# Attention's exponentials over a ring of three PSUM banks: two banks per instruction, then one

**Trace summary.** One profiled execution on the slowest core, in us unless ns is written; L12 is line 12 of the kernel. 1 busy time (PEld: TensorE's weight loads), 2 busy tenths in 40 slices (PEclk: granted clock), 3 DMA queues, 4 the chain that ended last, 5 costly groups with the idle time before them and its releaser, 6 DMA issues. The chain is left out here.

```text
span 1790.8 us, 35905 instructions
## 1 busy us (share of the span) xinstructions
PE 1403.8 (78%) x9802; PEld 779.2 (44%) x9802; DVE 1333.2 (74%) x2924; ACT 1016.3 (57%) x1944; POOL 689.6 (39%) x1118
## 2 busy tenths in 40 slices
PE   6588799999999999999956739999715442699991
PEld 2288133333333333333335627777512332577771
DVE  6601799998999999999725548877576888697774
ACT  2300388888888888888824434566542332356661
POOL 2400444444444444444300561166600046505653
PEclk8689699999999999999967758999957665799996
DMA  6974254444444455444444213487320001327764
GB/s 124 185 182 111 73 123 119 117 118 114 117 117 119 120 122 120 116 118 116 104 124 113 75 46 108 118 234 226 104 94 6 1 24 33 117 55 220 232 184 150
DMA packets 338667, 210.34 MB, mean 117 GB/s; under 512 B 125119, under 2 KB 294724, under 8 KB 338532
## 3 DMA queue, kind: packets, MB, share of 16 engines
q1 hardware_dynamic: 289808, 170.49, 36.8%
q0 software_dynamic: 34560, 31.84, 6.6%
q10 hardware_dynamic: 14212, 7.01, 1.4%
HBM read 129.97 MB, written 82.39 MB: 119 GB/s over the span
## 5 line engine op out<-in xcount | busy, mean ns | idle before, releaser
L774 DVE TENSOR_REDUCE at_qmax<-at_ps_s 128x1 f32<-128x512 f32 x1024 | 631.8, 682 | 57.9 <-PE at_ps_s L806 55.9
L747 ACT ACTIVATE at_probs<-at_ps_st 128x512 f32<-128x512 f32 x1024 | 572.6, 602 | 114.2 <-PE at_ps_st L821 101.8
L806 PE MATMUL at_ps_s<-at_ka,at_qa 56*128 56x512 bf16 x1024 | 345.5, 394 | 20.1 <-DMA at_ka<-s_k 16.1
L821 PE MATMUL at_ps_st<-at_qa,at_ka 59*128 59x512 bf16 x1024 | 339.0, 386 | 20.0 <-DMA at_qa<-at_mT 10.2
L827 PE MATMUL at_ps_o<-at_probs,at_va 128*9 128x256 f32 x4096 | 318.2, 382 | 17.6 <-ACT at_oT L758 8.9
L1484 POOL DMA_INDIRECT s_ys<-f_yt,f_slot_id x184 | 188.4, 1024 | 230.7 <-ACT f_yt L1505 187.4
L1514 ACT ACTIVATE f_h<-f_psH,f_bias 128x512 f32<-128x512 f32 x248 | 170.9, 689 | 166.2 <-PE f_psH L1661 163.9
L1109 POOL DMA_INDIRECT s_xs<-kp_f,kp_pos x104 | 113.6, 1092 | 228.2 <-DVE kp_pos L1098 123.5
L1611 DVE TENSOR_TENSOR f_hl<-f_h,f_hh 128x512 fp32r<-128x512 f32 x248 | 174.1, 702 | 8.5
L821 PEld LDWEIGHTS at_ps_st<-at_qa,at_ka 59*128 59x128 bf16 x1024 | 78.7, 93 | 228.2 <-issue 123.4
L688 POOL DMA_DIRECT2D at_ka<-s_k x256 | 146.9, 575 | 49.8 <-PE at_ps_st L821 28.3
(11 more groups left out here) (290 smaller groups left out, 2225.2 us busy)
## 6 DMA issues: line engine op xcount, KB each, us to landing
f_wt<-s_wsp SPq DMA_DIRECT2D x92, 512.0 KB, 4.4
s_xs<-at_blank SPq DMA_DIRECT2D x130, 262.0 KB, 4.6
at_qa<-s_q SPq DMA_DIRECT2D x128, 96.0 KB
at_ka<-s_k POOLq DMA_DIRECT2D x256, 48.0 KB, 3.1
f_xt<-s_xs SPq DMA_DIRECT2D x46, 262.0 KB, 3.8
s_wsp<-at_wsplit SPq DMA_DIRECT2D x64, 144.0 KB, 2.3
rb_window<-s_table SPq DMA_DIRECT2D x16, 516.0 KB, 4.4
at_wraw<-in_Wraw SPq DMA_DIRECT2D x64, 72.0 KB, 2.1
```

What stands on the lines that cost most here:

```text
L747: act.activation(probs[:, j // 2, ds(j % 2, 512)], ps_st[:, slot(p, j), :], ACT.Exp).then_inc(exp_done, 1)
L774: dve.tensor_reduce(qmax[:, b % 2, u // 2, u % 2:u % 2 + 1], ps_s[:, slot(b, u), :], AX_X, ALU.max).then_inc(max_done, 1)
L806: pe.matmul(ps_s[:, slot(b, u), :], qa[rows, b, ds(u // 2, P)], ka[rows, b, ds(u % 2, 512)], start=True, stop=True).then_inc(s_done, 1)
L821: pe.matmul(ps_st[:, slot(b, j), :], ka[rows, b, ds(j // 2, P)], qa[rows, b, ds(j % 2, 512)], start=True, stop=True).then_inc(st_done, 1)
```

**Starting point.**

| what | before |
|---|---|
| median of 3 runs | 1790.97 us (1786.8 to 1795.32) |
| the profiled execution | 1792.5 us, span 1790.8 us |
| TensorE (PE) busy over the span | 1403.8 us, 78% |
| VectorE (DVE) | 1333.2 us, 74% |
| ScalarE (ACT) | 1016.3 us, 57% |
| GpSimd (POOL) | 689.6 us, 39% |
| exponentials of the attention (L747) | 1024, 572.6 us busy, mean 602 ns |

**Computes.**

```python
att = jnp.einsum('nqd,nkd->nqk', qm, km)      # 64 heads, 1024 x 1024 scores, depth 8
att = jax.nn.softmax(att, axis=-1)
...
att_out = jnp.einsum('nqk,nkd->nqd', att + batch_pos, vm)
```

**Patch.** Only ScalarE's loop of the attention is touched. Where a chunk falls on bank 0 of the ring and is not the last of its head, one exponential takes banks 0 and 1 together (1024 columns), waits until both have been written and counts both when it ends. A chunk in bank 2, and a chunk 15 in bank 0 or a chunk 0 in bank 1, is taken by an exponential of 512 columns. The small copies between the exponentials keep their chunk numbers, and follow the exponential that holds the chunk. `RING`, the matmuls and their order stay.

```diff
--- before.py
+++ after.py
@@ -739,24 +739,33 @@
             act.dma_start(identb[:, :], w["identb"]).then_inc(const_in, 16)
             copy_mT(0, 0, 0)
 
+            def between(n, i, p, j):
+                if j == 2 and p % 2 == 1 and (not isinstance(n, int) or n > 1):
+                    token_out(pair_of(i, p - 1), i - 1 if p == 1 else i, (p // 2 + 1) % 2)
+                if j == MJ + 2 and (not isinstance(n, int) or n + 1 < HEADS):
+                    copy_mT(n + 1, i if p < 3 else i + 1, (p + 1) % 4)
+                if j == 4 and (not isinstance(n, int) or n > 0):
+                    prev = (p + 3) % 4
+                    act.wait_ge(pv_done, KT * n)
+                    if not isinstance(n, int) or n > 4:
+                        at_least(act, tok_mm, pair_of(i, p) - 1 if p % 2 == 0 else pair_of(i, p + 1) - 1)
+                    act.copy(oT[:, prev // 2, :, prev % 2, :],
+                             ps_o[:, 0:256].rearrange("q (g r) -> q g r", g=NG // 4)).then_inc(oT_done, 1)
+
             def step(n, i, p):
-                for j in range(CH):
-                    act.wait_ge(st_done, CH * n + j + 1)
-                    if j % 2 == 0:
-                        at_least(act, pv_done, KT * (n - 1) + j // 2 + 1)
-                    act.activation(probs[:, j // 2, ds(j % 2, 512)], ps_st[:, slot(p, j), :], ACT.Exp
-                                   ).then_inc(exp_done, 1)
-                    if j == 2 and p % 2 == 1 and (not isinstance(n, int) or n > 1):
-                        token_out(pair_of(i, p - 1), i - 1 if p == 1 else i, (p // 2 + 1) % 2)
-                    if j == MJ + 2 and (not isinstance(n, int) or n + 1 < HEADS):
-                        copy_mT(n + 1, i if p < 3 else i + 1, (p + 1) % 4)
-                    if j == 4 and (not isinstance(n, int) or n > 0):
-                        prev = (p + 3) % 4
-                        act.wait_ge(pv_done, KT * n)
-                        if not isinstance(n, int) or n > 4:
-                            at_least(act, tok_mm, pair_of(i, p) - 1 if p % 2 == 0 else pair_of(i, p + 1) - 1)
-                        act.copy(oT[:, prev // 2, :, prev % 2, :],
-                                 ps_o[:, 0:256].rearrange("q (g r) -> q g r", g=NG // 4)).then_inc(oT_done, 1)
+                j = 0
+                while j < CH:
+                    first = slot(p, j)
+                    wide = 2 if first == 0 and j + 1 < CH else 1
+                    act.wait_ge(st_done, CH * n + j + wide)
+                    if wide == 2 or j % 2 == 0:
+                        at_least(act, pv_done, KT * (n - 1) + (j + wide - 1) // 2 + 1)
+                    act.activation(probs[:, :, :].rearrange("q k x -> q (k x)")[:, j * 512:(j + wide) * 512],
+                                   ps_st[:, first:first + wide, :].rearrange("q b x -> q (b x)"), ACT.Exp
+                                   ).then_inc(exp_done, wide)
+                    for done in range(j, j + wide):
+                        between(n, i, p, done)
+                    j += wide
 
             rounds(act, HEADS, 4, step)
             act.wait_ge(pv_done, KT * HEADS)
```

**Predicted.** VectorE's maxima and TensorE's fixed order were taken to bound the kernel. Longer bank cycles added 1.0 to 1.8 us a head, 64 to 115 us over 64 heads; 95 was taken, giving 1885 us, range 1835 to 1945.

**Outcome.** The edit cost 6.6% of the run time.

The kernel takes 1909.5 us (median of 4 runs, 1908.0 to 1915.4) against 1793.1 us before (median of 4, 1786.8 to 1795.5). The ratio is 1.0661, with a 95% interval of 1.0623 to 1.0699; that is about 118 us by the ratio, and 116 us by the two medians.

A forecast was written before the change was run, and what follows sets the result against it.

The forecast's parts named there:

- The pace and what bounds it: Attention loop: VectorE's maxima and TensorE's fixed order set the pace, 11.0 us a head; ScalarE follows.
- The size of the saving: ScalarE's exponentials: one of 1024 columns takes 0.94 us, 0.18 less than two; about 0.9 us a head, off the path.
- The cycle of three banks: Ring of scores: three chunks take 1.8 us without values matmuls between the two chunks, about 2.7 us with them.
- The handoffs: Between engines in the cycle of three chunks: an estimated 0.15 us each; the sum adds 0.15 and 0.1 us.
- Six chunks: Attention head, two kinds of cycle alternating: 4.5 us, against 3.67 at VectorE's pace and 4.1 with all gaps.
- the other gaps of a head: Attention head: it grows to 12.0 us if they vanish behind the new wait, to 12.8 if they stay.
- the forecast's sum: Attention, 64 heads: 1.0 to 1.8 us more a head, 64 to 115 us; 95 taken.
- The strongest way to the other side: Attention loop: short handoffs, bank cycles hidden in present gaps, ScalarE's saving removes waits; about 1775 us, chance of faster 0.07.

**Why the forecast of slower was right, and where its sizes were off.**

The forecast was 1885 us, 1835 to 1945; the kernel took 1909.5 us, against 1793.1 before.

**The main cause** is the room in the ring. The ring of scores has three PSUM banks; an exponential of 1024 columns starts 0.17 us after the second is written and holds both for the 1.02 us that it runs, and TensorE, whose work stands in one fixed order, can write only the third. It then has to write both banks again before ScalarE can start its next wide exponential. So the two engines take turns, and VectorE, fed by the same order, starves. The number that shows it: keeping instructions of 512 columns but making each pair start late and be released late, as the wide one does, gave 1914.4 us beside 1784.3 before, the whole loss with no wide instruction at all. The late start alone gave 1817.3 us and the late release alone 1813.6. The other side points the same way: with four banks for these scores, two for the maxima and every pair wide, and ScalarE's copy of the finished head put ahead, the kernel took 1838.7 us, and 1840.5 us with the same banks and narrow exponentials. Only one in eight of its wide exponentials had values matmuls between its chunks, so that this second test is mostly one of the milder kind.

**The pace and what bounds it** were read rightly. In the attention loop before, TensorE, VectorE and ScalarE were busy for 471, 457 and 421 us of 500, at 11.0 us a head, and ScalarE's own work wasn't the bound. It shrank by 38 us over the kernel, to no profit.

**The size of the saving was overstated.** The forecast put the wide exponential at 0.94 us by the slope between a copy of 256 columns and an exponential of 512, and it measured 1.02; two narrow ones took 1.09 from the start of the first to the end of the second, where each wide one was written as two of them. By that the saving is 0.06 us a pair, and by ScalarE's busy time over the kernel, 38 us for 320 pairs, 0.12; the forecast had 0.18. But it lay off the path.

**The cycle of three banks**, from one wide exponential to the next, was the heart of the sum. The forecast had 1.8 us where no values matmuls lie between the two chunks and 2.7 where they do. Undisturbed ones in the trace take 1.94 and 2.59 us, but over heads 4 to 59 the means are 2.06 and 2.74: where the copy that is told of below falls in, a cycle takes 3.37 us, and where matmuls for the output tokens lie in between, 2.38 to 2.93. The handoffs, put at 0.15 and 0.1 us, measured 0.06 (ScalarE to TensorE) and 0.17 (TensorE to ScalarE). The kinds don't alternate as the forecast said, but four heads have ten pairs of each, so that its average holds. That most of the loss lies with the pairs that have values matmuls in between was right: with only the others wide, the loss was 30 us of 118. By the forecast's 1.8 us, less than the 2.06 that three chunks took before, these should have cost nothing; 11 of the 30 us are the copy that is told of below.

**Six chunks were put at 4.5 us, and took 4.80.** This is the term that was mis-sized: 4.5 us for six of a head's sixteen chunks makes the forecast's 12.0 us a head, its lower value, and 2.06 + 2.74 = 4.80, one cycle of each kind, makes the 12.8 us that a head took. The forecast had 12.8 too, as its upper value, if the other gaps of a head stayed beside the new cycles, but no sum leads to it; 12.0 and the present gaps of 1.2 us a head (11.0 less sixteen maxima at 0.61) would be 13.2. That the upper value met the measured one is luck. Some of the old waits did shrink, the one at the end of a head by 0.36 us in the mean. The result, +118 us by the ratio, lies just above the forecast's sum (64 to 115) and above the 95 that was taken.

**One cost wasn't in the forecast**: the copy of the finished head's output, which frees the bank that the next head's first values matmuls need. It keeps its chunk number, 4, but follows the exponential that holds that chunk. Where chunks 4 and 5 are one exponential, in one head of four, the interval from score matmul 6 to 7 grew from 1.32 to 2.07 us: 0.75 x 16 heads is 12 us, a tenth of the loss. With every pair wide and four banks the same thing, 0.64 us in every head, made up all of a 41 us difference, and it went when the copy was put ahead.

**The strongest way to the other side**, short handoffs and cycles that hide in present gaps, failed on the measured cycle, though the handoffs were short: every cycle with values matmuls between the two chunks takes 2.58 us or more, and three chunks took 2.06 us before with all gaps in; the others, at 2.06 us in the mean, win nothing back.

The Trainium skill, Perfetto Trace Analysis, Optimizing Scalar/DVE Operations, says that grouping into larger operations can help "if the engine is saturated", and that where ScalarE or VectorE aren't saturated but cause bubbles on other engines, "breaking up instructions may allow work to be completed sooner". This case's traces agree for the ring of three banks: the exponentials were busy for 573 us of the 700 from the first to the last of them (208 to 907 us of the span before), and grouping them raised TensorE's idle time ahead of the score matmuls from 20 to 107 us. With four banks grouping them neither won nor cost.

The Trainium skill, PSUM — Partial Sum Buffer, Specifications (TRN2), gives eight banks a partition. The kernel declares eight, three and three for the rings and one each for output and tokens, and no run here asks for more: the fourth bank came from the ring of the maxima, and with exponentials of 512 columns that kernel took 1840.5 us beside 1792.4.

**What to carry to other kernels.**

Before merging reads of a ring, count the banks that stay free for the producer while the merged one runs. Here producer and consumer took turns with one bank of three left free, and with two of four they did not; other ring sizes were not tried. Ask what else stands in the producer's order between the chunks of one merged read, since it delays the next read: 2.59 us a cycle with values matmuls there, 1.94 without. And look at the small operations that a merged instruction pushes back: one copy of 0.37 us that frees a bank cost 41 us when it slipped behind a 1.02 us exponential.

**What wasn't expected of the hardware.**

A late start alone (1.8%) and a late release alone (1.6%) don't add up to both together (7.4%); the kernel before had some slack in each cycle of three chunks (2.06 us against 1.84 of VectorE's work at 0.61 us a chunk) that may absorb much of one of them, which no run here shows. An exponential of 1024 columns measured 1.02 us in every kernel, against 0.60 for a single one of 512 and 1.09 for two that run back to back, so that joining such a pair saves only 0.06 us.
